# Small SBUF operations of four stages go from VectorE to GpSimd, three copies to ScalarE, and a top-k shift takes three operations

### What does this kernel compute?

```python
x = L0(x, cond, ctx)                              # experts
h = ln(x) * (1 + sc_msa) + sh_msa                 # L1
x = x + window_self_attn(h, w_qkv) * g_msa        # qkv1, windows of 64
h = ln(x) * (1 + sc_mca) + sh_mca
scores = einsum('bqhd,bkhd->bhqk', q(h), k(ctx)) / sqrt(8)     # q1, 1601 keys
top_s, top_i = top_k(scores, 16)                  # the best 16 of 1601
x = x + (softmax(top_s) @ v[top_i]) @ w_co * g_mca
x = x + swiglu(ln(x) * (1 + sc_mlp) + sh_mlp) * g_mlp          # mlp1
x = x + g_sa * self_attn(ln(x) * (1 + sc_sa) + sh_sa)          # L2: qkv2
x = x + cross_attn(ln(x), ctx)                                 # q2, 1601 keys
x = x + g_ff * gelu_mlp(ln(x) * (1 + sc_ff) + sh_ff)           # mlp2
return x + cross_attn(ada_ln(x), ctx)                          # L3: q3
```

### What does the change do?

In four stages, (q1, b=1) and (mlp1, qkv2, q2, b=0), GpSimd takes the residual add, the normalised rows and the rest and middle part of the split; VectorE keeps the multiply by the gate, the statistics, and everything that reads PSUM. Three copies of a turned attention output, s instances 1 and 2 and x instance 0, go to ScalarE. `find_shift` of a top-k step makes the negated shift in three operations, and GpSimd negates it at the start of `split_shift`. The lengths in `plan` follow, so `arrange` makes a new order.

```diff
+LATE_STAGES = ((1, 1), (0, 2), (0, 3), (0, 4))
+LATE_TURNS = (("s", 1), ("x", 0), ("s", 2))
...
+        late = (b, t) in LATE_STAGES
+        if late:
+            add("POOL", ("lateadd", b, t), 1.3, after, rank)
+            after = [(("lateadd", b, t), 0.15)]
         add("DVE", ("stats", b, t), 0.85, after, rank)
         add("POOL", ("root", b, t), 1.1, [(("stats", b, t), 0.15)], rank)
-        add("DVE", ("rows", b, t), 0.65, [(("root", b, t), 0.15)], rank)
+        rows_made = ("laterows" if late else "rows", b, t)
+        add("POOL" if late else "DVE", rows_made, 1.0 if late else 0.65, [(("root", b, t), 0.15)], rank)
...
+        if late:
+            add("POOL", ("laterem", b, t), 2.2 if both else 1.1, [(("vals", b, t), 0.15)], rank)
...
-        add("DVE", ("turnC", l, a), 0.45, ...
+        add("ACT" if (l, a) in LATE_TURNS else "DVE", ("turnC", l, a), 0.45,
...
+                    if lanes[l].steps[n][3] == "topk":
+                        pool.tensor_scalar(whole, least_shift[:, n % 2, :], -1.0, None, ALU.mult).then_inc(negated, 1)
+                        pool.wait_ge(negated, n + 1)
...
+                def late_add(b, t):
...
+                    x = X[:, b * QT:(b + 1) * QT, :]
+                    pool.tensor_tensor(x, x, gated[b], ALU.add).then_inc(late_added, 1)
+                def late_rows(b, t):
+                    pool.wait_ge(root_ready, nth("root", b, t))
+                    for i in range(QT):
+                        last = pool.tensor_scalar(normed[b][:, i, :], X[:, b * QT + i, :], mean_var[b][:, i, 0:1],
+                                                  inverse[b][:, i:i + 1], ALU.subtract, ALU.mult)
+                    last.then_inc(late_rows_ready, 1)
+                def late_remain(b, t):
...
+                    for k in range(n):
+                        pool.tensor_tensor(remains[b][k], value[b][k], parts[b][k][:, 0, :], ALU.subtract).then_inc(late_part, 1)
+                    for k in range(n):
+                        pool.wait_ge(late_part, begun + k + 1)
+                        last = pool.tensor_copy(parts[b][k][:, 1, :], remains[b][k])
+                    last.then_inc(late_mids_ready, 1)
...
+                def copy_out(l, a):
+                    act.wait_ge(out_turned[l], nth("turn", l, a))
...
+                    act.activation(o_norm_t[l][:, :], bank("turn", l, a)[:, 0:T], ACT.Copy).then_inc(out_copied[l], 1)
...
                         dve.scalar_tensor_tensor(stat[l][:, 3, :], least, -1.0, biggest, ALU.mult, ALU.max).then_inc(link, 1)
-                        dve.tensor_scalar(stat[l][:, 2, :], biggest, -1.0, EXP_SPAN, ALU.mult, ALU.add).then_inc(link, 1)
-                        dve.wait_ge(link, 3 * n + 1)
-                        dve.scalar_tensor_tensor(stat[l][:, 4, :], stat[l][:, 3, :], TIE_MARGIN, least, ALU.mult, ALU.subtract
+                        dve.wait_ge(link, 2 * n + 1)
+                        dve.scalar_tensor_tensor(stat[l][:, 4, :], stat[l][:, 3, :], -TIE_MARGIN, least, ALU.mult, ALU.add
                                                  ).then_inc(link, 1)
-                        dve.tensor_tensor(stat[l][:, n % 2, :], stat[l][:, 2, :], stat[l][:, 4, :], ALU.min).then_inc(shift_known, 1)
+                        dve.scalar_tensor_tensor(least_shift[:, n % 2, :], biggest, EXP_SPAN, stat[l][:, 4, :], ALU.subtract, ALU.max
+                                                 ).then_inc(shift_known, 1)
```

More of the change, by code:

```diff
@@ L426, in small @@
         one = "early" if b == 0 and t < 2 else "one"
+        late = (b, t) in LATE_STAGES
+        if late:
+            add("POOL", ("lateadd", b, t), 1.3, after, rank)
+            after = [(("lateadd", b, t), 0.15)]
         add("DVE", ("stats", b, t), 0.85, after, rank)
         add("POOL", ("root", b, t), 1.1, [(("stats", b, t), 0.15)], rank)
-        add("DVE", ("rows", b, t), 0.65, [(("root", b, t), 0.15)], rank)
-        add("PE", ("turnx", b, t), 0.7, [(("rows", b, t), 0.15)], rank, (one, ("turnx", b, t)))
+        rows_made = ("laterows" if late else "rows", b, t)
+        add("POOL" if late else "DVE", rows_made, 1.0 if late else 0.65, [(("root", b, t), 0.15)], rank)
+        add("PE", ("turnx", b, t), 0.7, [(rows_made, 0.15)], rank, (one, ("turnx", b, t)))
         add("ACT", ("xt", b, t), 0.6, [(("turnx", b, t), 0.2)], rank, None, [("turnx", b, t)])
@@ L446, in small @@
             add("PE", ("down", b, t), 3.2, ready, rank, (one, ("down", b, t)))
+            if (b, t + 1) in LATE_STAGES:
+                add("DVE", ("mlpgate", b, t), 0.6, [(("down", b, t), 0.2)], rank, None, [("down", b, t)])
+                return [(("mlpgate", b, t), 0.15)]
             add("DVE", ("mlpx", b, t), 1.1, [(("down", b, t), 0.2)], rank, None, [("down", b, t)])
@@ L451, in small @@
         add("ACT", ("vals", b, t), 1.9 if both else 1.0, [(("projqk", b, t), 0.2)], rank, None, [("projqk", b, t)])
-        add("DVE", ("rem", b, t), 1.5 if both else 0.75, [(("vals", b, t), 0.15)], rank)
-        add("POOL", ("lo", b, t), 1.4 if both else 0.7, [(("rem", b, t), 0.15)], rank)
+        if late:
+            add("POOL", ("laterem", b, t), 2.2 if both else 1.1, [(("vals", b, t), 0.15)], rank)
+        else:
+            add("DVE", ("rem", b, t), 1.5 if both else 0.75, [(("vals", b, t), 0.15)], rank)
+        add("POOL", ("lo", b, t), 1.4 if both else 0.7, [(("laterem" if late else "rem", b, t), 0.15)], rank)
         if both:
@@ L518, in attend @@
                 free = [(("split", l, n - 2), 0.15)] if n >= 2 else []
-                add("DVE", ("known", l, n), 1.0 if kind == "topk" else 0.3, known + free, soon - 0.5)
+                add("DVE", ("known", l, n), 0.8 if kind == "topk" else 0.3, known + free, soon - 0.5)
                 known = [(("known", l, n), 0.15)]
@@ L562, in attend @@
         add("PE", ("turn", l, a), 0.7, [(("norm", l, 4 * a + 3), 0.15)], -1500, (one, ("turn", l, a)))
-        add("DVE", ("turnC", l, a), 0.45, [(("turn", l, a), 0.2)] + ([(("proj", l, a - 1), 0.1)] if a > 0 else []), -1500, None,
-            [("turn", l, a)])
+        add("ACT" if (l, a) in LATE_TURNS else "DVE", ("turnC", l, a), 0.45,
+            [(("turn", l, a), 0.2)] + ([(("proj", l, a - 1), 0.1)] if a > 0 else []), -1500, None, [("turn", l, a)])
         add("PE", ("proj", l, a), 1.5, [(("turnC", l, a), 0.15)], -1500, (one, ("proj", l, a)))
+        after_it = STAGES.index({"s": ("qkv1", "qkv2"), "x": ("q1", "q2", "q3")}[l][layer]) + 1
+        if (b, after_it) in LATE_STAGES:
+            add("DVE", ("xgate", l, a), 0.55, [(("proj", l, a), 0.2)], -1500, None, [("proj", l, a)])
+            return [(("xgate", l, a), 0.15)]
         add("DVE", ("addx", l, a), 1.0, [(("proj", l, a), 0.2)], -1500, None, [("proj", l, a)])
@@ L727, in net @@
         left = {l: sb(f"left_{l}", [128, HQ * QT]) for l in LANES}
+        least_shift = sb("least_shift", [128, 2, HQ * QT])
         partial = sb("partial", [128, 2, 4, HQ * QT])
@@ L770, in net @@
         s_ready, s_free, seconds_ready, first_ready = per_lane("s_ready"), per_lane("s_free"), sem("seconds_ready"), sem("first_ready")
-        link, shift_known = sem("link"), sem("shift_known")
+        link, shift_known, negated = sem("link"), sem("shift_known"), sem("negated")
         pool_step, parts_ready, shift_turned, shift_copied = (
@@ L779, in net @@
         x_added = per_lane("x_added")
+        late_added, late_rows_ready, late_part, late_mids_ready = (
+            sem(name) for name in ("late_added", "late_rows_ready", "late_part", "late_mids_ready"))
         v_loaded, v_rest_loaded = per_lane("v_loaded"), sem("v_rest_loaded")
@@ L784, in net @@
             sem(name) for name in ("qk_made", "vals_ready", "remain_part", "mids_ready", "split_ready", "v_projected", "v_ready"))
-        up_made, silu_ready, gelu_ready, swiglu_ready, down_made, mlp_gated, mlp_added = (
-            sem(name) for name in ("up_made", "silu_ready", "gelu_ready", "swiglu_ready", "down_made", "mlp_gated", "mlp_added"))
+        up_made, silu_ready, gelu_ready, swiglu_ready, down_made, mlp_added = (
+            sem(name) for name in ("up_made", "silu_ready", "gelu_ready", "swiglu_ready", "down_made", "mlp_added"))
+        mlp_gated = [sem(f"mlp_gated{b}") for b in range(B)]
         stored, v_stored = ([sem(f"{what}{b}") for b in range(B)] for what in ("stored", "v_stored"))
@@ L804, in wait_for @@
             kind, at = work[0], work[1]
+            if kind == "turnC":
+                eng.wait_ge(out_copied[at], work[2] + 1)
+                return
+            if kind == "xgate":
+                eng.wait_ge(gated_ready[at], QT * (work[2] + 1))
+                return
+            if kind == "mlpgate":
+                eng.wait_ge(mlp_gated[at], QT)
+                return
             signal = {"red": s_free, "shiftC": shift_copied, "exp": p_ready, "ocopy": o_copied, "norm": norm_ready,
-                      "turnC": out_copied, "addx": x_added, "pv": pv_done}.get(kind)
```

(73 more changed lines are left out.)

### What did one profiled run look like?

One profiled execution on the slowest core, in us unless ns is written; L12 is line 12 of the kernel. 1 busy time (PEld: TensorE's weight loads), 2 busy tenths in 40 slices (PEclk: granted clock), 3 DMA queues, 4 the chain that ended last, 5 costly groups with the idle time before them and its releaser, 6 DMA issues.

```text
span 1025.3 us, 27065 instructions; the slowest of 8 cores (1007.3 to 1025.3 us)
## 1 busy us (share of the span) xinstructions
PE 821.6 (80%) x11064; PEld 481.2 (47%) x11064; DVE 762.6 (74%) x1217; ACT 659.8 (64%) x1260; POOL 156.3 (15%) x408
## 2 busy tenths in 40 slices
PE   6449886645777777887687789996899999999997
PEld 5228764423333333333342333564555666566664
DVE  6735133489998999999899997667577788688870
ACT  4132134312777778887564689984776888788896
POOL 3120332213332324100001000001000000000000
PEclk9569795755898999999888999998999999999999
DMA  8678115243224343320103112224032234223200
GB/s 214 104 173 222 44 28 136 66 73 74 75 68 113 84 100 85 69 68 12 37 8 87 38 36 62 64 56 112 11 89 63 68 81 88 58 55 80 51 4 7
DMA packets 73984, 75.91 MB, mean 74 GB/s; under 512 B 10233, under 2 KB 66103, under 8 KB 71736
## 3 DMA queue, kind: packets, MB, share of 16 engines
q1 hardware_dynamic: 73430, 74.09, 31.1%
q10 hardware_dynamic: 432, 0.10, 0.0%
HBM read 50.20 MB, written 23.86 MB: 72 GB/s over the span
## 4 chain that ended last, share of the span: by engine, by line
PE 45%; DVE 19%; ACT 11%; issue 6%; DMA 4%; SPq 1%; POOL 0%; ACTq 0%; DVEq 0%
PE net_psum L1100 13%; PE net_psum L1053 11%; PE net_psum L1073 9%; ACT net_probs L1279 8%; DVE net_space L1388 6%; DVE net_top_a L1384 5%; DVE net_top_b L1404 4%; PE net_psum L1081 2%; DVE net_partial L1398 2%; ACT net_space L1266 2%; DMA net_side_space<-ctx_turned 1%; PE net_psum L1175 1%; PE net_psum L1160 1%; DVE net_stat_s L1398 1%; PE net_psum L1184 1%
## 5 line engine op out<-in xcount | busy, mean ns | idle before, releaser
L1279 ACT ACTIVATE net_probs<-net_psum,net_exp_bias_plain 128x512 f32<-128x512 f32 (+1 forms) x464 | 284.3, 688 | 63.5 <-PE net_psum L1073 61.1
L1398 DVE TENSOR_REDUCE net_partial<-net_psum 128x1 f32<-128x512 f32 (+1 forms) x416 | 252.6, 662 | 58.9 <-PE net_psum L1053 58.3
L1053 PE MATMUL net_psum<-ks_cross,qs_cross 128*32 128x512 bf16 (+3 forms) x2304 | 220.7, 340 | 47.9 <-DVE net_space L1388 38.5
L1073 PE MATMUL net_psum<-qs_cross,ks_cross 128*32 128x256 bf16 (+1 forms) x3680 | 228.8, 274 | 24.6 <-ACT net_probs L1279 15.7
L1100 PE MATMUL net_psum<-net_probs,net_values_x 128*32 128x256 f32 (+1 forms) x2496 | 171.2, 389 | 13.6 <-ACT net_probs L1279 11.4
L1073 PEld LDWEIGHTS net_psum<-qs_cross,ks_cross 128*32 128x32 bf16 (+1 forms) x3680 | 126.8, 97 | 103.1 <-ACT net_probs L1279 39.3
L1279 ACT ACTIVATE net_probs<-net_psum,net_exp_bias_topk 128x512 f32<-128x512 f32 (+1 forms) x208 | 135.3, 688 | 35.4 <-PE net_psum L1081 34.8
L1266 ACT ACTIVATE net_space<-net_psum 128x512 bf16<-128x512 f32 (+1 forms) x208 | 116.8, 597 | 26.5 <-PE net_psum L1073 26.3
L1053 PEld LDWEIGHTS net_psum<-ks_cross,qs_cross 128*32 128x32 bf16 (+1 forms) x2304 | 76.4, 97 | 114.1 <-DVE net_space L1388 42.2
L1384 DVE MAX8 net_top_a<-net_psum 128x8 f32<-128x1601 f32 x64 | 116.6, 1821 | 16.8 <-PE net_psum L1053 16.5
L1404 DVE MAX8 net_top_b<-net_space 128x8 f32<-128x1601 f32 x64 | 116.9, 1826 | 1.7
(11 more groups left out here) (260 smaller groups left out, 893.9 us busy)
## 6 DMA issues: line engine op xcount, KB each, us to landing
ks_cross<-k_cross SPq DMA_DIRECT2D x72, 300.2 KB
k_cross<-net_side_space SPq DMA_DIRECT2D x30, 192.0 KB
net_values_x<-v_cross SPq DMA_DIRECT2D x12, 432.0 KB, 4.2
v_cross<-net_side_rows SPq DMA_DIRECT2D x30, 144.0 KB
qs_cross<-q_parts SPq DMA_DIRECT2D x24, 150.0 KB, 6.8
q_parts<-w_mod_sb SPq DMA_DIRECT2D x15, 192.0 KB, 2.6
q_parts<-w_first_sb SPq DMA_DIRECT2D x15, 192.0 KB, 2.4
ks_self<-k_self SPq DMA_DIRECT2D x48, 48.0 KB
```

The lines of the kernel that those rows point to most:

```text
L1053: last = pe.matmul(out[s0:s1, at:at + c1 - c0], qs[l][g][0:ROWS_ALL, h, qt * 128 + s0:qt * 128 + s1], ks[l][g][0:ROWS_ALL, h, c0:c1], star ...
L1073: last = pe.matmul(bank("st", l, n, u)[s0:s1, i * width:(i + 1) * width], ks[l][g][0:ROWS_ALL, h, c * 128 + s0:c * 128 + s1], qs[l][g][0:R ...
L1279: act.activation(probs[0:p, slot["probs", l, n, c][0], q0:q0 + BANK], bank("st", l, n, u)[0:p, :], ACT.Exp, bias=exp_bias["topk" if kind = ...
L1398: dve.tensor_reduce(out, psum[:, first_bank, 0:k * width].rearrange("p (k n) -> p k n", k=k), AX.X, ALU.max, negate=True).then_inc(s_free[ ...
```

### What were the times without the change?

| what | of the page |
|---|---|
| PE, DVE, ACT, POOL busy | 80%, 74%, 64%, 15% |
| PE in 40 slices | 6449886645777777887687789996899999999997 |
| DVE in 40 slices | 6735133489998999999899997667577788688870 |
| ACT in 40 slices | 4132134312777778887564689984776888788896 |
| MAX8 (L1384), MATCH_REPLACE8 (L1388), MAX8 (L1404), 64 each | 116.6, 116.3, 116.9 us, all on DVE |
| granted clock of the slowest core, all eight | 0.901, 0.901 to 0.921 |

### What was predicted before the run?

The prediction took VectorE to bound the top-k part, from about 200 to 600 us, and TensorE to take over afterwards. Of 9.7 us leaving VectorE it expected some 8 us to come through: 1015 us, range 1005 to 1025.

### What happened to the run time?

The kernel now needs 1.6% more time.

The changed kernel is slower: 1.0159 times the time before, with a 95% interval of 1.0115 to 1.0203. The profiled execution took 1037.24 us.

What follows compares the result with a forecast made beforehand.

Steps and rivals of the forecast that it cites:

- The amounts that leave VectorE: Top-k part: normalised rows 2.7 us, residual adds 1.7, rests with casts 2.8, shift operations 1.3, copies 1.2; together 9.7 us.
- The 2.7 us of waits for GpSimd's reciprocal root: VectorE groups of the normalised rows: their wait for GpSimd's root, 2.7 us, was to go in part too.
- The price on GpSimd: Top-k part: GpSimd pays about 0.6 us for 128x128, but is busy under a fifth of the stretch, with slack.
- VectorE bounds that part: Top-k, about 200 to 600 us: VectorE busy 38.97 of 40 us; (q2, b=0) can't start before its last tile.
- The order of work is drawn up anew: Whole kernel: a reason, beside TensorE's and ScalarE's attention work in the chain, to expect some 8 of the 9.7 us.
- Unchanged work: After 600 us: TensorE takes over as the limit, at nine tenths in most slices, with its work unchanged.
- The strongest way to the other side: VectorE's statistics wait for GpSimd's add behind side work, and the new order delays a self-attention step: 1028 us.

### Why was the prediction wrong?

The prediction was 1015 us, with 1005 to 1025 as the range, and 7% for slower by over 1%. The time rose by 1.6%. Main cause: the change altered the lengths in the planner, the planner drew up a new order for every engine, and in the new list of SP, the engine that issues these DMAs, three small transfers that TensorE was about to need, the queries of two attention steps and the softmax shift rows of one, stood behind bulk loads. With only these three issues put back, and all the moved operations still on GpSimd and ScalarE, the ratio was 0.9986 (0.9954 to 1.0017); with only these issues moved in the kernel before, it was 1.0163 (1.0119 to 1.0207), the whole slowdown.

- **The amounts that leave VectorE** were right as counts, but not as time won: the prediction had 9.7 us in normalised rows, adds, rests, shift operations and copies, and the groups of the new profile are missing just these counts at the same mean times (0.34, 0.42 and 0.29 us for rows, adds or rests, and casts). The durations of VectorE's instructions add up to 9.6 us less on core 3, but neighbours overlap in the profile, and its busy time, which counts an overlap once, fell by 6.5 us there (763.1 to 756.6) and by 6.3 in the median of the cores. The 2.7 us of waits for GpSimd's reciprocal root, which were to go in part, are 2.7 us still. Nor were all pieces in the stretch that VectorE was to bound: those of (q1, b=1), the first cross attention's stage of sequence 1, ran near 200 us, where VectorE was only 4 to 8 tenths busy. The price on GpSimd was set too low, 0.80 us for a normalised row instead of some 0.6, and an add took 0.72 us against 0.42 on VectorE; with the moved work on its new engines and all lists in the old order the kernel took 1.0033 times the old time (1.0005 to 1.0061), so that was a small matter. The Trainium skill, "GPSIMD Engine Reference", section "Engine selection", puts an elementwise operation with two inputs at about twice VectorE's time; the add of this trace, 0.72 to 0.42, agrees roughly.
- **"VectorE bounds that part", up to the last top-k tile,** is the step that failed for the gain. VectorE was 97% busy in the stretch that was read, at 400 us; from 480 to 600 us, where most of the moved work runs, it was still busy for 113.2 of 120 us (core 3), so its share alone gave no warning. But there it serves sequence 0's stages from a fixed list between the top-k tiles, and the attention of the top-k steps is the later event: the last top-k shift, which VectorE writes when it is through with the last tile, came 7.5 us earlier after the change (593.4 against 600.9 us, medians of the cores), and the output of that step at 647.3 against 647.4. TensorE is busy for 34.9 of the 35 us from 610 to 645 us on core 3, before and after; that it holds back this output was not tested by a run. When some 13 us of VectorE's work (eight MAX8 at 0.22 instead of 1.83 us) were cut from the last top-k step of the kernel before, the ratio was 0.9995 (0.9964 to 1.0027): VectorE stood waiting, up to 3.5 us at a time, for self-attention sums and for the next scores. With the moved work in the old order the last shift didn't come earlier at all (602.3 us). A busy share close to one had been taken for a bound.
- **"The order of work is drawn up anew"** was named, as a reason to take a little off the gain. It was the largest term: of the 9.7 us the prediction took off 1.7 for it and for the chain's other parts, and in SP's list alone it cost some 17 us (1.0159 against 0.9986). The second cross attention of sequence 1, (q2, b=1), is steps 12 to 15 of the x lane, the lane of the cross attentions; a step's first scores need its queries, and its scores with the softmax shift added need the rows that hold the shift. The new order put 900 KB of keys for step 14 ahead of the queries of steps 12 and 13, and the keys of step 15 with the rest of that attention's values ahead of the shift rows of step 12. The queries of step 12 then took 7.6 us from issue to landing instead of 2.5 (core 3). TensorE stood idle for 5.8 to 8.2 us and for 4.1 to 5.5 us on all eight cores, where before it had at most 3.1 us near the first place and none at the second. Put back alone, the queries brought 1.0159 down to 1.0067; the shift rows took the rest.
- **"Unchanged work" of TensorE after 600 us** was right as a count, and misled: work that is unchanged still waits for transfers whose order has changed. The idle time is not all: from the shift of x step 11 to that of step 13 the kernel after took 61.8 us instead of 46.9, that is 14.9 more (medians of the cores). On core 3 it is 62.6 instead of 45.7, 16.9 more, and the two gaps, 6.5 and 4.9 us less the 1.5 that it had before, are 9.9 of it. After each of the two stops TensorE ran on at the lower of its two clock levels, 1.2 of 2.4 GHz: the granted clock was 0.50 from 751 to 755 and from 780 to 786 us, where the kernel before had 1.00 from 750 to 780 us, and groups of eight matmuls that otherwise take 0.40 us took 0.62. TensorE was busy for these 10 us, so by the two durations the clock cost some 3.5 us (an estimate). What the remaining 3.5 us of core 3 are stays open.
- **The strongest way to the other side** was put down to VectorE's statistics waiting for GpSimd's add. Such waits are there, 0.8 us in all on the slowest core from 120 to 620 us, but the slowdown doesn't come from them: with the three issues put back it is gone, and they are still 0.8 us. The same passage had the new order delay a self-attention step; the delay fell on transfers of a cross attention instead. A range up to 1025 us left no room for a stall elsewhere.

The Trainium skill, "DMA: Bandwidth & Descriptors", section "Queues, rings and completion order", says that the DMAs which SP issues share one row of rings, and that each DMA engine takes the descriptors of a ring in their order. The trace agrees: shift rows issued at 773.22 us behind keys and values let TensorE go on at 779.12 us, 4.86 us late, and with the same rows issued ahead of those loads there is no wait.

Left open: from the shift of step 13 to that of step 23, the last, the kernel after is 5 us faster than the kernel before (202.1 against 207.3 us). Kernels with the order of before lie between 202.7 and 207.3 us in this stretch, so it may be no effect of the change. No run was made with the shift rows alone put back.

### What carries over to other kernels?

Where one planner orders all queues, a change of engine or of an assumed length is a change of every list: compare the order of DMA issues of both kernels around each wait for a transfer, before the compute is blamed. A plan that gives a transfer a fixed latency is blind to the bytes queued ahead of it; let small transfers that are needed next go ahead of prefetches. A load that waits for its buffer also holds up what stands behind it in a fixed list. And a busy engine isn't yet the limit, not even at nineteen parts in twenty: ask, where the moved work stands, whether the next event (here an attention step's output) moves when that engine gets done sooner.

### What did the runs show of the hardware that wasn't expected?

Two displacements in one list of DMAs were worth as much as the whole slowdown: moving the key loads of two steps, and some value loads, ahead in SP's list of the old kernel, with no work added, made two gaps of some 7.5 us in TensorE on each core and cost 1.6% of the time. Ahead of the second, 4.3 us weren't transfer at all: the shift rows were ready, and SP, whose list is fixed, waited for the buffers of the loads ahead of them and issued those first. One gap cost more than its length: behind a stop of 6.5 us in the changed kernel the next 10 us ran at a mean granted clock of 0.73 where the kernel before had 1.00. A query load of 150 KB took 2.5 us from issue to landing ahead of the key loads and 7.6 us behind 900 KB of them (core 3). GpSimd's normalised row of 128x128 with two per-row operands took 0.80 us, against 0.61 for a product with one.
